# Indirect transfers sent in step with finished groups, and fewer gathered tiles added between stagings

## The chip, the cores and the metric

One NeuronCore of a Trainium2 chip runs the whole program. The metric is the device time of one execution in microseconds (us), shown as the median of several runs. TensorE (PE), VectorE (DVE), ScalarE (ACT), GpSimd (POOL) and SyncE (SP) run their own instruction streams and meet through semaphores; 16 DMA engines move data between the on-chip memory and HBM.

## The reference

The input x has 4 x 1024 tokens of width 128, in float32. Four layers follow, each on a normalized x and added to it:

```
x = x + attn_a(norm(x))      # encoder layer with random-feature attention, and its FFN
x = x + ffn(norm(x))         # mixture of experts, called stage m in the kernel
x = x + attn_b(norm(x))      # causal softmax attention, 16 heads of 8
x = x + ffn(norm(x))         # the same mixture of experts again, stage n

# ffn: 160 experts, 8 chosen for each token
probs = sigmoid(x @ router_w.T + expert_bias)
top_w, top_idx = top_k(probs, 8)
top_w = top_w / (sum(top_w) + 1e-9) * 2.5
h = silu(einsum('th,eih->eti', x, w_gate))        # inner width 64
routed = einsum('eti,ehi->th', h * combine, w_down)
out = routed + silu(x @ w_gate_shared.T) @ w_down_shared.T
```

## The kernel before

Tokens are handled in 32 tiles of 128 (`TILES`), in two halves of 16 tiles (`TPH`). A routing stage computes for each token its 8 experts, the weights `w8` and the eight slots `place` into which its row goes. Slots lie in HBM: `slots_in[h]` holds the rows of half h sorted by expert, `slots_out[h]` the experts' results. A *scatter* is one indirect DMA from GpSimd that writes the 128 rows of one tile for one of its 8 choices into `slots_in`; a half needs 16 x 8 = 128 of them. A *gather* is one indirect DMA that reads 128 result rows back for a tile and a choice; a half needs 128 as well. Each moves 128 rows of 512 bytes.

The slots of a half are cut into 72 groups of 4 x 128 slots (`HALF_GROUPS`): 40 static groups, in which each quarter belongs to a fixed expert, and 32 dynamic groups (`DYN_GROUPS`) for experts with more than 128 tokens. `group_order` puts 8 static groups first and then static and dynamic groups in turn, so that dynamic group d is number 9 + 2d of its half, counted from 0.

`experts` runs the halves one after the other. For each group SP loads the rows (`rows`, 4 buffers, 256 KB), PE turns them (`psX`), ACT copies them (`xT`), PE multiplies with the gate weights (`psH`), ACT applies silu (`hT`), PE multiplies with the down weights (`psY`), ACT copies the result to `y` and increments `y_ready`, and SP stores it to `slots_out` (`stored`, 4 semaphores). For dynamic groups VectorE copies the weights of the four experts from `wgd` to `staged_w` (4 buffers); `stage_weights(h, d)` waits until the down product of dynamic group d - 4 is done.

Beside that, GpSimd first sends the scatters of half 1 that are still missing: 64 in stage m, all 128 in stage n. SP loads the first rows of half 1 only when all 128 scatters of half 1 have landed. GpSimd then waits for these too and for all stores of half 0, and issues the 128 gathers of half 0 beside the groups of half 1. In stage n (`out` is given) it waits for all stores of half 1 and issues 128 more gathers; in stage m that second half is gathered later, in the attention stage b. `Gather.issue` writes into a ring of 4 tiles (`RING`): the first gather of tile i waits for `added` of tile i - 3, that is until tile i - 4 has been added. `Gather.add` on VectorE weighs the eight rows of a tile, sums them and adds them to x.

VectorE's program in `experts`: all 32 stagings of half 0; then those of half 1, with one tile added behind every second of them from d = 5 (14 tiles); then the rest, 2 tiles in m and 18 in n. The next stage (a layer normalization) starts when all engines have come through the block. In stage n SP stores each of the four batches of `out` when its 8 tiles are added.

Of the kernel before, what the change touches and what calls it, by code (L numbers as in the profile page):

```python
# [41 lines left out]
EXPERTS, TOPK, INTER = 160, 8, 64  # L42
ROUTED_SCALE = 2.5
HALVES = 2
GROUP = 4
TPH = TILES // HALVES
# [4 lines left out]
HALF_GROUPS = STATIC_GROUPS + DYN_GROUPS  # L51
# [9 lines left out]
COMBINES = len(COMBINE_STEPS)  # L61
DEEP = 4
STAGED = 4
RING = 4
PICKED = 32768.0
LATER_SLOTS = float(P * (EXPERTS - 1))
# [839 lines left out]
class Gather:  # L906


    def __init__(self, nc, G, first, m):
        self.nc, self.G, self.first, self.asked = nc, G, first, 0  # L910
        self.gathered = [m.sem(f"gathered{i}") for i in range(RING)]
        self.added, self.weighed = m.sem("added"), m.sem("weighed")

    def rows(self, i):
        r = i % RING
        return self.G.xs[r // 2][:, TOPK * (r % 2):TOPK * (r % 2 + 1), :]

    def issue(self, pool, count):
        for n in range(self.asked, self.asked + count):
            i, k = divmod(n, TOPK)  # L920
            t = self.first + i
            if k == 0 and i >= RING:
                pool.wait_ge(self.added, i - RING + 1)
            self.nc.gpsimd.indirect_dma_start(self.rows(i)[:, k, :], None, self.G.slots_out[t // TPH],  # L924
                                              bass.IndirectOffsetOnAxis(self.G.place[:, t, k:k + 1], 0)
                                              ).then_inc(self.gathered[i % RING], 16)
        self.asked += count

    def weigh(self, act, i):

        t, rows8 = self.first + i, self.rows(i)
        act.wait_ge(self.gathered[i % RING], 16 * TOPK * (i // RING + 1))
        for k in range(TOPK):
# [370 lines left out]
def experts(nc, stage, G, S, scatter, out=None):  # L1304
# [3 lines left out]
    with Memory(nc, stage) as m:  # L1308
        rows = m.sbuf("rows", [P, DEEP, GROUP, DM])
        xT = m.sbuf("xT", [P, 2, HALF])  # L1310
        staged_w = m.sbuf("staged_w", [P, STAGED, GROUP, INTER + DM])
        hT = m.sbuf("hT", [P, 2, GROUP // 2, P])
# [4 lines left out]
        gather = Gather(nc, G, 0, m)  # L1317
        flat = "p j d -> p (j d)"
        src, dst = ([s.rearrange("(g p j) d -> g p (j d)", p=P, j=GROUP) for s in slots] for slots in (G.slots_in, G.slots_out))
        order = group_order()  # L1320
        dynamic_at = [i for i, (_, d) in enumerate(order) if d is not None]
        rows_landed = [m.sem(f"rows_landed{i}") for i in range(DEEP)]
        stored = [m.sem(f"stored{i}") for i in range(DEEP)]
        x_turned, xT_ready, staged, up_done, hT_ready, down_done, y_ready, out_stored = (m.sem(n) for n in (
            "x_turned", "xT_ready", "staged", "up_done", "hT_ready", "down_done", "y_ready", "out_stored"))
        block = m.block()

        @block.sync
        def _(sp):
            def load(h, i):  # L1330
                n = h * HALF_GROUPS + i
                sp.dma_start(rows[:, n % DEEP, :, :].rearrange(flat), src[h][order[i][0]]).then_inc(rows_landed[n % DEEP], 16)

            def store(h, i):
                n = h * HALF_GROUPS + i
                sp.wait_ge(y_ready, n + 1)
                sp.dma_start(dst[h][order[i][0]], y[:, n % DEEP, :, :].rearrange(flat)).then_inc(stored[n % DEEP], 16)  # L1337

            for h in range(HALVES):
                sp.wait_ge(S.scattered[h], 16 * TPH * TOPK)  # L1340
                for i in range(DEEP):
                    load(h, i)
                for i in range(HALF_GROUPS):
                    if i + DEEP < HALF_GROUPS:
                        sp.wait_ge(x_turned, h * HALF_GROUPS + i + 1)
                        load(h, i + DEEP)
                    store(h, i)
            for s in stored:
                sp.wait_ge(s, 16 * HALVES * HALF_GROUPS // DEEP)
            if out is not None:  # L1350
                for b in range(BATCH):
                    sp.wait_ge(gather.added, TPB * (b + 1))
                    sp.dma_start(out[b].rearrange("(t p) d -> p t d", p=P), G.x[:, b, :, :]).then_inc(out_stored, 16)
                sp.wait_ge(out_stored, 16 * BATCH)

        @block.gpsimd
        def _(pool):
            scatter(TPH * TOPK - scatter.sent)
            pool.wait_ge(S.scattered[1], 16 * TPH * TOPK)
            for h in range(HALVES if out is not None else 1):  # L1360
                for s in stored:
                    pool.wait_ge(s, 16 * (h + 1) * HALF_GROUPS // DEEP)
                gather.issue(pool, TPH * TOPK)

        @block.tensor
        def _(pe):
# [8 lines left out]
            def up(n, g, d, ahead):  # L1375
# [7 lines left out]
                for j in range(GROUP):  # L1383
                    w = (staged_w[:, d % STAGED, j, :] if d is not None else G.wgd[:, GROUP * g + j, :])[:, 0:INTER]
                    last = nc.tensor.matmul(psH[INTER * (j % 2):INTER * (j % 2 + 1), n % 2, (j // 2) * P:(j // 2 + 1) * P], w,  # L1385
# [3 lines left out]
            def down(n, g, d):  # L1389
# [3 lines left out]
                for j in range(GROUP):  # L1393
                    part = slice(INTER * (j % 2), INTER * (j % 2 + 1))
                    w = (staged_w[part, d % STAGED, j, :] if d is not None else G.wgd[part, GROUP * g + j, :])[:, INTER:]
                    last = nc.tensor.matmul(psY[:, n % 2, j % 2, (j // 2) * DM:(j // 2 + 1) * DM], hT[part, n % 2, j // 2, :], w,  # L1396
# [46 lines left out]
        @block.vector  # L1443
        def _(dve):
            def stage_weights(h, d):
                _, e = nc.values_load_multi_w_load_instructions(
                    G.tile_expert[0:1, h, GROUP * d:GROUP * (d + 1)], engines=[mybir.EngineType.DVE], min_val=0, max_val=EXPERTS - 1,
                    skip_runtime_bounds_check_because="the plan clamps it to the last expert")
                if d >= STAGED:
                    dve.wait_ge(down_done, h * HALF_GROUPS + dynamic_at[d - STAGED] + 1)  # L1450
                elif h:
                    dve.wait_ge(down_done, (h - 1) * HALF_GROUPS + dynamic_at[DYN_GROUPS + d - STAGED] + 1)
                for j in range(GROUP):
                    last = nc.vector.tensor_copy(staged_w[:, d % STAGED, j, :],  # L1454
                                                 G.wgd[:].rearrange("p e i -> p (e i)")[:, bass.ds(e[j] * (INTER + DM), INTER + DM)])
                last.then_inc(staged, 1)

            for s in S.weights_landed:
                dve.wait_ge(s, 48)
            for d in range(DYN_GROUPS):  # L1460
                stage_weights(0, d)
            done = 0
            for d in range(DYN_GROUPS):
                stage_weights(1, d)
                if d % 2 and d >= STAGED:
                    gather.add(dve, done)
                    done += 1
            for i in range(done, TILES if out is not None else TPH):
                gather.add(dve, i)
# [621 lines left out]
```

## Time and profile before

| | |
|---|---|
| median of 3 runs | 2820.43 us (2817.4 to 2830.39) |
| profiled execution | 2827.83 us, its span 2826.1 us |
| mean granted TensorE clock | 0.821 |
| PE, DVE, ACT, POOL busy | 72%, 53%, 42%, 46% |
| stage m, first to last y | 984.6 to 1309.4 us |
| stage n, first to last y | 2320.4 to 2651.2 us |
| indirect transfers of POOL | 382.3 + 248.8 + 248.3 + 124.5 us busy, 1024 of them |

Times in rows count from the start of the span. A row of windows gives the stretch, its length, the busy time and (count) of PE, PEld, DVE, ACT and POOL, or of the one engine asked for, and then the granted TensorE clock as a share of 2.4 GHz, the mean busy share of the DMA engines and the GB/s that they moved. An engine's busy time says nothing of what it waits for: that is in the square brackets of a timeline row, as the idle time before the instruction and what ended it. "T" below is the end of the last y of a half, where the row of the last two y's gives their start and their time together.

### The profile page before, as it was taken

Reading aid. Unit: us, or ns where it says so; the run is one execution under the profiler, and the core shown is the slowest. Engines: PE = TensorE matmul, PEld = TensorE weight load, DVE = VectorE, ACT = ScalarE, POOL = GpSimd, SP = SyncE. Lnnn points to the kernel's source line nnn. Section 1 sums busy time; section 2 is a strip of 40 time slices with the busy share of each in tenths; the row PEclk is TensorE's granted clock in tenths of the full one; section 3 lists DMA queues with packets and bytes.
Section 4 is the critical chain, followed back from the end, with each engine's and each line's share of the span. In section 5 each row is a group of like instructions: output and inputs, shape, how many; then the busy total and the mean of one; then the engine's idle time right before and its main releaser. Section 6 shows DMA issues by size and latency. Waiting matters only on the chain. (4 is left out here: it accounts for less than half of the span.)

```text
span 2826.1 us, 41665 instructions
## 1 busy us (share of the span) xinstructions
PE 2030.6 (72%) x14049; PEld 1179.8 (42%) x14049; DVE 1504.3 (53%) x3977; ACT 1198.9 (42%) x2250; POOL 1301.9 (46%) x1345
## 2 busy tenths in 40 slices
PE   5896696597697489886788887439989658878400
PEld 3455355355355266554333332214344236655300
DVE  5567557657557511255666662847677361224322
ACT  0153253253253167664155555113556417756300
POOL 0032265365465470673144444002556327777676
PEclk9998798698698599998588885556899759989755
DMA  9500000000005887785412100061220389978521
GB/s 372 250 1 4 13 18 18 25 21 13 30 21 107 187 283 255 253 282 182 104 43 58 41 24 26 4 160 43 62 63 33 75 182 291 290 245 275 180 60 53
DMA packets 165150, 328.39 MB, mean 116 GB/s; under 512 B 32486, under 2 KB 48102, under 8 KB 160326
## 3 DMA queue, kind: packets, MB, share of 16 engines
q1 hardware_dynamic: 132172, 258.56, 30.4%
q0 software_dynamic: 32768, 67.17, 8.3%
q8 instruction: 114, 1.87, 0.3%
q14 instruction: 96, 0.79, 0.1%
HBM read 167.74 MB, written 157.48 MB: 115 GB/s over the span
## 5 line engine op out<-in xcount | busy, mean ns | idle before, releaser
L900 POOL DMA_INDIRECT slots_in<-g_xs,g_place x384 | 382.3, 996 | 307.9 <-ACT B_pT L1881 105.5
L924 POOL DMA_INDIRECT g_xs<-slots_out,g_place x256 | 248.8, 972 | 241.6 <-DMA slots_out<-m_y 83.9
L924 POOL DMA_INDIRECT r_xs<-slots_out,g_place x256 | 248.3, 970 | 102.5 <-issue 68.1
L1881 ACT ACTIVATE b_pT<-b_psE 128x512 f32<-128x512 f32 (+3 forms) x384 | 164.3, 492 | 175.8 <-PE b_psE L1774 174.6
L1903 DVE TENSOR_REDUCE B_peak<-B_psM 128x1 f32<-128x512 f32 (+3 forms) x384 | 189.9, 549 | 90.9 <-PE B_psM L1761 49.3
L1903 DVE TENSOR_REDUCE b_peak<-b_psM 128x1 f32<-128x512 f32 (+3 forms) x384 | 191.2, 550 | 81.4 <-PE b_psM L1761 52.0
L1881 ACT ACTIVATE B_pT<-B_psE 128x512 f32<-128x512 f32 (+3 forms) x384 | 161.9, 495 | 158.1 <-PE B_psE L1774 156.5
L1454 DVE COPY n_staged_w<-wgd 128x192 f32 x256 | 55.4, 278 | 229.9 <-PE n_psY L1396 226.9
L900 POOL DMA_INDIRECT slots_in<-r_xs,g_place x128 | 124.5, 973 | 113.4 <-POOLq L90 70.6
L1454 DVE COPY m_staged_w<-wgd 128x192 f32 x256 | 53.4, 269 | 227.8 <-PE m_psY L1396 224.5
L1756 PE MATMUL b_psM<-b_kS,b_qS 72*128 72x384 bf16 (+3 forms) x320 | 120.9, 391 | 44.3 <-DMA b_kS<-k_parts 21.0
L1756 PE MATMUL B_psM<-B_kS,B_qS 72*128 72x384 bf16 (+3 forms) x320 | 113.8, 371 | 48.4 <-DMA B_kS<-k_parts 40.0
L1372 PE MATMUL n_psX<-g_ident,n_rows 128*128 128x128 f32 x576 | 99.1, 297 | 59.0 <-DMA n_rows<-slots_in 58.0
L1372 PE MATMUL m_psX<-g_ident,m_rows 128*128 128x128 f32 x576 | 99.1, 297 | 55.0 <-DMA m_rows<-slots_in 54.3
L1417 ACT ACTIVATE n_xT<-n_psX 128x512 f32<-128x512 f32 x144 | 86.0, 597 | 118.3 <-PE n_psX L1372 118.3
L1417 ACT ACTIVATE m_xT<-m_psX 128x512 f32<-128x512 f32 x144 | 86.0, 597 | 107.2 <-PE m_psX L1372 107.2
L1774 PE MATMUL b_psE<-b_qS,b_kS 75*128 75x512 bf16 (+3 forms) x384 | 121.1, 393 | 11.6 <-ACT b_pT L1881 9.7
L1774 PE MATMUL B_psE<-B_qS,B_kS 75*128 75x512 bf16 (+3 forms) x384 | 110.9, 363 | 4.8 <-ACT B_pT L1881 2.8
L1786 PE MATMUL b_psV<-b_pT,b_vb 128*32 128x512 f32 (+3 forms) x768 | 105.0, 626 | 8.9 <-POOL b_pT L1728 8.6
L1786 PE MATMUL B_psV<-B_pT,B_vb 128*32 128x512 f32 (+3 forms) x768 | 90.6, 546 | 16.8 <-POOL B_pT L1728 16.5
L1372 PEld LDWEIGHTS n_psX<-g_ident,n_rows 128*128 128x128 f32 x576 | 63.4, 146 | 89.7 <-DMA n_rows<-slots_in 78.3
L464 PE MATMUL a__psA<-a_wk,a_xnT 128*128 128x512 f32 x128 | 67.8, 656 | 45.2 <-POOL a__v L425 45.2
(466 smaller groups left out, 4800.5 us busy)
## 6 DMA issues: line engine op xcount, KB each, us to landing
slots_in<-g_xs SPq DMA_DIRECT2D x36, 1024.0 KB
m_rows<-slots_in SPq DMA_DIRECT2D x144, 256.0 KB
slots_out<-m_y SPq DMA_DIRECT2D x144, 256.0 KB
n_rows<-slots_in SPq DMA_DIRECT2D x144, 256.0 KB
slots_out<-n_y SPq DMA_DIRECT2D x144, 256.0 KB
wgd<-in_w_downT SPq DMA_DIRECT2D x16, 1280.0 KB, 18.3
wgd<-in_w_gateT SPq DMA_DIRECT2D x8, 1280.0 KB, 20.2
slots_in<-g_xs,g_place POOLq DMA_INDIRECT x384, 2.2
```

The source lines that it names most:

```text
L464: last = nc.tensor.matmul(psA[:, w, :], xT[:, t * P:(t + 1) * P], wk[:, w * HALF:(w + 1) * HALF], start=True, stop=True)
L900: self.nc.gpsimd.indirect_dma_start(self.G.slots_in[self.h], bass.IndirectOffsetOnAxis(self.G.place[:, TPH * self.h + t, k:k + 1], 0), sel ...
L924: self.nc.gpsimd.indirect_dma_start(self.rows(i)[:, k, :], None, self.G.slots_out[t // TPH], bass.IndirectOffsetOnAxis(self.G.place[:, t, ...
L1372: last = nc.tensor.transpose(psX[:, n % 2, j * P:(j + 1) * P], rows[:, n % DEEP, j, :], G.ident[:])
L1417: nc.scalar.activation(xT[:, n % 2, :], psX[:, n % 2, :], ACT.Copy).then_inc(xT_ready, 1)
L1454: last = nc.vector.tensor_copy(staged_w[:, d % STAGED, j, :], G.wgd[:].rearrange("p e i -> p (e i)")[:, bass.ds(e[j] * (INTER + DM), INTER ...
L1756: last = nc.tensor.matmul(psM[:, bank, 0:edge], qS[0:STACK, g, h, qt * P:(qt + 1) * P], kS[0:STACK, g, h, kh * HALF:kh * HALF + edge], sta ...
L1774: nc.tensor.matmul(psE[:, j % BANKS, q0:HALF], kS[0:STACK + 3, g, h, kt * P:(kt + 1) * P], qS[0:STACK + 3, g, h, half * HALF + q0:(half + ...
L1786: last = nc.tensor.matmul(psV[32 * h:32 * h + 32, half, q0:HALF], vb[:, kt, g * HG + h, :], pT[:, e % KEPT, h, q0:HALF], start=(kt == 0), ...
L1881: nc.scalar.activation(pT[:, e % KEPT, h, q0:HALF], psE[:, j % BANKS, q0:HALF], ACT.Exp, scale=SCALE).then_inc(e_taken, 1)
L1903: nc.vector.reduce_max(to, psM[:, bank, 0:size], AX.X).then_inc(m_taken, 1)
```

## The change

GpSimd no longer sends its scatters and gathers without a pause. A helper `spaced` cuts them into bundles of 3; before the bundle that begins with number n it waits until (n / 3) x 2 groups of the running half have their y, at most 72. It is used for the scatters beside half 0 and for the gathers beside half 1. The final 128 gathers of stage n are sent as before. VectorE adds a gathered tile behind every third staging (d = 8, 11, ..., 29: 8 tiles) and leaves the rest, 8 in m and 24 in n, for the end of its program.

```diff
+SPACED, SPACING = 3, 2
...
         @block.gpsimd
         def _(pool):
-            scatter(TPH * TOPK - scatter.sent)
+            def spaced(issue, count, first):
+
+                for n in range(0, count, SPACED):
+                    done = min(n // SPACED * SPACING, HALF_GROUPS)
+                    if done:
+                        pool.wait_ge(y_ready, first + done)
+                    issue(min(SPACED, count - n))
+
+            spaced(scatter, TPH * TOPK - scatter.sent, 0)
             pool.wait_ge(S.scattered[1], 16 * TPH * TOPK)
-            for h in range(HALVES if out is not None else 1):
+            for s in stored:
+                pool.wait_ge(s, 16 * HALF_GROUPS // DEEP)
+            spaced(lambda count: gather.issue(pool, count), TPH * TOPK, HALF_GROUPS)
+            if out is not None:
                 for s in stored:
-                    pool.wait_ge(s, 16 * (h + 1) * HALF_GROUPS // DEEP)
+                    pool.wait_ge(s, 16 * HALVES * HALF_GROUPS // DEEP)
                 gather.issue(pool, TPH * TOPK)
...
             for d in range(DYN_GROUPS):
                 stage_weights(1, d)
-                if d % 2 and d >= STAGED:
+                if d % 3 == 2 and d >= 2 * STAGED:
                     gather.add(dve, done)
                     done += 1
```

## Rows read from the trace of the kernel before

**Rows 1.** The page: busy time of the engines, and VectorE's copies of staged weights.

```profile
PE 2030.6 (72%) x14049; PEld 1179.8 (42%) x14049; DVE 1504.3 (53%) x3977; ACT 1198.9 (42%) x2250; POOL 1301.9 (46%) x1345
...
L1454 DVE COPY m_staged_w<-wgd 128x192 f32 x256 | 53.4, 269 | 227.8 <-PE m_psY L1396 224.5
```

**Rows 2.** Stretches: m0 with scatters, m0 without, m1, n0, n1; busy, count, clock, DMA.

```profile
1004.00:1054.00 50.00, 45.07 (x442) 32.26 (x443) 9.62 (x44) 34.46 (x66) 38.10 (x40) 0.93 0.87 278
1060.00:1130.00 70.00, 64.56 (x684) 46.18 (x682) 13.03 (x68) 53.59 (x103) 0.00 (x0) 1.00 0.76 254
1160.00:1300.00 140.00, 117.87 (x1208) 83.19 (x1209) 65.28 (x184) 95.19 (x182) 107.09 (x109) 0.99 0.87 277
2330.00:2465.00 135.00, 121.14 (x1252) 85.80 (x1250) 25.50 (x118) 98.41 (x188) 99.57 (x103) 0.99 0.92 293
2495.00:2645.00 150.00, 128.33 (x1303) 90.51 (x1301) 66.94 (x187) 102.69 (x196) 114.94 (x116) 0.98 0.87 279
```

**Rows 3.** The same stretches, the y activation alone (0.597 us for a group).

```profile
1004.00:1054.00 50.00, 13.14 (x22) 0.93 0.87 278
1060.00:1130.00 70.00, 20.32 (x34) 1.00 0.76 254
1160.00:1300.00 140.00, 35.86 (x60) 0.99 0.87 277
2330.00:2465.00 135.00, 37.35 (x63) 0.99 0.92 293
2495.00:2645.00 150.00, 38.85 (x65) 0.98 0.87 279
```

**Rows 4.** Waits in 1160 to 1300, then in 1060 to 1130: total, times, longest.

```profile
PE m_psX L1372 <- DMA m_rows<-slots_in: 19.2, 29, 2.4
...
PE m_psX L1372 <- DMA m_rows<-slots_in: 4.0, 5, 1.4
```

**Rows 5.** Timelines of ACT, SP and POOL, end of n0: start, length, instruction, idle before.

```profile
2467.28 0.60 ACT L1429 ACTIVATE n_y<-n_psY 128x512 f32<-128x512 f32 x1
...
2469.21 0.60 ACT L1429 ACTIVATE n_y<-n_psY 128x512 f32<-128x512 f32 x1
...
2470.55 1.15 ACT L1429 ACTIVATE n_y<-n_psY 128x512 f32<-128x512 f32 x2 [0.26 <-PE n_psY L1396]
...
2478.86 4.20 SPq L1332 DMA_DIRECT2D n_rows<-slots_in  x5
...
2476.61 0.97 POOL L900 DMA_INDIRECT slots_in<-r_xs,g_place  x1 [0.30 <-issue]
2479.10 1.00 POOL L924 DMA_INDIRECT g_xs<-slots_out,g_place  x1 [1.53 <-DMA slots_in<-r_xs,g_place]
```

**Rows 6.** Timelines of ACT and POOL, end of n1 and of the kernel.

```profile
2650.63 1.15 ACT L1429 ACTIVATE n_y<-n_psY 128x512 f32<-128x512 f32 x2 [0.26 <-PE n_psY L1396]
...
2654.77 0.95 POOL L924 DMA_INDIRECT g_xs<-slots_out,g_place  x1 [9.41 <-DMA slots_out<-n_y]
...
2815.03 0.95 POOL L924 DMA_INDIRECT r_xs<-slots_out,g_place  x1 [0.30 <-issue]
```

**Rows 7.** Timelines of ACT, POOL and VectorE, end of m1 and the next stage.

```profile
1308.87 1.15 ACT L1429 ACTIVATE m_y<-m_psY 128x512 f32<-128x512 f32 x2 [0.26 <-PE m_psY L1396]
...
1303.43 0.95 POOL L924 DMA_INDIRECT r_xs<-slots_out,g_place  x1 [0.30 <-issue]
...
1306.34 1.23 DVE L944 TENSOR_TENSOR r_xs<-r_xs,g_w 128x1024 f32<-128x1024 f32 x1 [4.54 <-DMA r_xs<-slots_out,g_place]
...
1309.27 0.29 DVE L949 TENSOR_TENSOR g_x<-g_x,r_xs 128x128 f32<-128x128 f32 x1
1313.85 3.19 DVE L150 BATCH_NORM_STATS2 b_stats<-g_x 128x6 f32<-128x128 f32 x16 [4.29 <-PEq L90]
```

**Rows 8.** Stretches in which the first groups of n1 and of n0 run.

```profile
2485.00:2490.00 5.00, 4.32 (x29) 3.03 (x29) 0.00 (x0) 1.96 (x4) 3.78 (x5) 0.50 0.32 94
...
2315.00:2320.00 5.00, 4.31 (x28) 3.07 (x24) 0.00 (x0) 1.96 (x4) 3.78 (x5) 0.50 0.35 111
```

## The prediction

> **What bounds the kernel now.** I read the page first, then the windows of the expert stages, then their ends instruction by instruction. TensorE, the busiest engine, is busy 72% of the span [rows 1], so no engine bounds the whole; the change touches only the two expert stages, m and n, each with two halves of 72 groups, called m0, m1, n0, n1 here. In a stretch of m0 in which GpSimd sends nothing, ScalarE finishes groups at 70 us / (20.32/0.597) = 2.06 us each [rows 2, 3]. With gathers beside, m1 takes 140/(35.86/0.597) = 2.33 us and n1 150/(38.85/0.597) = 2.31 us; n0 with scatters takes 135/(37.35/0.597) = 2.16 us. The DMA share goes from 0.76 to 0.87 to 0.92 with them [rows 2], and TensorE's wait for loaded rows from 4.0 us in 70 to 19.2 us in 140 [rows 4]. So the stages are bound by TensorE's chain, with row loads added where the indirect transfers crowd them.
>
> GpSimd is just as near to being a bound. Before, one transfer costs it 0.97 + 0.30 us = 1.27 us [rows 5]; 128 of them cost 162 us, about what 72 groups take (72 x 2.25 = 162). In n0 it is even a little late: the last scatter starts at 2476.61 while the last y ended at 2471.70, and the loads of n1 (2478.86) wait for it [rows 5]. In n1 it waits 9.4 us for the stores and then runs 128 more gathers to the end, (2815.03 - 2654.77)/127 = 1.26 us each [rows 6]. That tail is serial: every microsecond by which its start moves is a microsecond of the kernel.
>
> **The change part by part.** (1) *The rate.* Three transfers (3.8 us of GpSimd) are allowed per two groups (4.3 to 4.7 us). The sent number per group falls from 109/60.1 = 1.81 (m1), 116/65.1 = 1.78 (n1), 103/62.6 = 1.65 (n0) [rows 2, 3] to 1.5. But 72 groups then allow only 108 transfers: the bundle with n = 108 asks for min(108/3 x 2, 72) = 72 groups. The other 20 of 128 start when the experts of that half are through. m0 has only 64 left to send, its last gate is group 42, and they are spread inside the half: nothing.
>
> (2) *End of n0.* Let T be the end of the last y. The last y's come quickly: group 70's ends at T - 1.9, and GpSimd's bundle for gate 70 takes 3.8 us, so the 20 start at T + 1.9. The last starts at T + 1.9 + 19 x 1.27 = T + 26.0, and the loads follow 2.25 us behind its start as they do now (2476.61 to 2478.86) [rows 5]: T + 28.3. Now it is 2478.86 - 2471.70 = T + 7.2. **+21.1 us**, all on the path, since PE, ACT and the loads have nothing else.
>
> (3) *Added tiles.* VectorE adds 8 tiles (d = 8, 11, ..., 29) among the stagings in place of 14. The ring holds 4 tiles, so gather n = 96 (tile 12) waits for the ninth add, which now stands behind the staging of d = 31, and that waits for group 64's down, about T - 1.9 - 6 x 2.25 - 0.6 = T - 16. Behind it 4 copies of 0.27 us [rows 1] and an add of 3.2 us (1306.34 to 1309.56 [rows 7]): free at about T - 11.5, where gate 64 alone would be T - 15.4. Four bundles without a pause from there end at T + 3.7, so the 20 start 2 us later than in n0.
>
> (4) *End of m1.* The last of the 20 starts at T + 3.7 + 19 x 1.26 = T + 27.6. Its add starts 2.9 us later (1303.43 to 1306.34) and takes 3.2: T + 33.7. The next stage's first VectorE work needs all adds. It now starts at 1313.85, T + 3.8 with T = 1310.02: 4.3 us behind the last add, 3.8 behind the last y, whose store also has to land [rows 7]. Behind an add alone it is between 0 and 4.3 us; I take 1.7, since the store is the longer way: T + 35.4. **+31.6 us.** Now all gathers start by 1303.43 and the add ends before T: that cover is what goes.
>
> (5) *End of n1.* The 20 start at T + 3.7 and the final 128 follow at T + 3.7 + 20 x 1.26 = T + 28.9; now they start at 2654.77 with T = 2651.78, T + 3.0 [rows 6]. The stores that they wait for now have landed long before. **+25.9 us.** Behind the start nothing changes: the same 128 gathers, each tile's add in the shadow of the next tile's.
>
> (6) *What pacing gives back.* Fewer transfers beside the groups: by T 105 in m1 and n1 for 128, 107 in n0 for 124. By the slope between the rows, (2.33 - 2.06)/1.81 = 0.15 and (2.31 - 2.06)/1.78 = 0.14 us per gather, 0.10/1.65 = 0.06 us per scatter: 23 x 0.15 + 23 x 0.14 + 17 x 0.06 = 7.7 us. If bytes per second were the limit instead, a group's 524 KB and 66 KB per transfer at 277 to 293 GB/s: (524 + 1.5 x 66)/279 = 2.23 us and the like, some 6 + 5 + 3 = 14 us. No row shows a pace of 1.5 beside a group, so the bounds are nothing (no slope in this region) and a return to the 2.06 us of the free stretch, 72 x (0.27 + 0.25 + 0.10) = 45 us. I take 10 us, near the slope, because 1.5 is nearer to the 1.8 of the rows than to none.
>
> The Trainium skill's page "DMA: Bandwidth & Descriptors" (Specifications) gives an HBM limit of about 358 GB/s for a core. By it the 277 to 293 GB/s of these stretches are no ceiling, and pacing would give nothing back: the sum would be +79. The rows disagree as far as groups do slow down well below that figure, at a DMA share of 0.87 to 0.92, but the page speaks against a large gain [rows 2].
>
> (7) *Nothing.* GpSimd's added waits are hidden while it stays ahead: it has 0.5 to 0.9 us to spare per bundle. Behind each of its waits only its own transfers stand. The longer idle of TensorE at the end of n0 costs no clock: already after the 7 us of now the granted clock is 0.50 when n1's first group runs, as at the start of n0, after a long idle [rows 8]. VectorE's six fewer adds beside the stagings free nothing (its copies wait for TensorE).
>
> Sum: 21.1 + 31.6 + 25.9 - 10 = **+69 us**. On the profiled execution (2827.83 us, span 2826.1) that is 2897; it lies 7.4 us above the median of the three runs (2820.43), so the median I forecast is **2890 us**.
>
> **The rivals.** *Relief.* The crowding stems from bunched transfers, and any pause lets the row loads through: all halves go at 2.06 us. For it: the row waits nearly vanish without transfers [rows 4]. Against: at 1.5 per group five sixths of the load stays, and the bundles come back to back. 2820.4 + 78.6 - 45 = 2854.
> *Other side, floor.* Loads landing always in time let the groups run at TensorE's own beat, 1.93 us between two y's [rows 5]. Then m1, n1, n0 gain 72 x (0.40 + 0.38 + 0.23) = 73 us and m0 its 42 paced groups x (50/(13.14/0.597) - 1.93 = 0.34) = 14 us: 2820.4 + 78.6 - 87 = 2812, not slower. It decides from 79/258 = 0.3 us a group on. Against it: even the stretch with no transfers at all ran at 2.06.
> *Lag.* Each wait costs GpSimd more than the spare time (1 us: 4.8 us a bundle against 4.5), it falls behind the gates by 36 x 0.3 = 10 us a half, and more than 20 are left: 2890 + 30 = 2920. Against: released by a landed transfer, it started 0.25 us after the loads released by the same one [rows 5].
> *It doesn't do it.* The gates never hold GpSimd and the 20 find cover. The gate of 72 can't be passed early, and no engine works beside the leftovers; only if the count of groups were reached long before T could it be, 2820.
>
> **How the numbers follow.** Forecast 0.76, relief 0.10, floor 0.03, lag 0.08, no effect 0.03. The forecast's own range, (6) from nothing to 20 us and a few us of spread between runs, is 2877 to 2902. The whole range takes in relief and half the way to lag: 2856 to 2907. A measurement of this kernel tells about 0.5% from no change; floor and no effect both may fall within that: faster 0.03, same 0.04, slower 0.93.
>
> **What would show it.** POOL in n0: 108 scatters by T in threes, then 20 at 1.27 us with PE idle about 28 us. In m1 20 to 22 gathers after the last y and first VectorE work of the next stage about 35 us behind it. In n1 about 148 gathers behind the last y instead of 128. Groups at 2.25 to 2.3 us (m1, n1) and 2.13 to 2.15 us (n0). Wrong if groups drop to 2.1 us or below, or if fewer than 15 transfers stand behind T.

## The result and the profile after

The changed kernel took 2900.02 us (median of 10 runs, 2890.12 to 2918.27), the kernel before 2825.09 us beside it (median of 10): a ratio of 1.0263, 95% interval 1.0233 to 1.0293. It is slower, by about 75 us between medians where 69 were forecast. The profiled execution has a span of 2894.5 us, 68.4 more than before, and that difference can be laid out piece by piece.

| piece, from the timelines | before | after | difference |
|---|---|---|---|
| m0, first loads to last y | 162.5 | 157.7 | -4.8 |
| m1, the same | 173.0 | 166.4 | -6.6 |
| last y of m1 to next stage's first VectorE work | 3.8 | 37.8 | +33.9 |
| n0, first loads to last y | 162.1 | 159.1 | -3.0 |
| last y of n0 to first loads of n1 | 7.2 | 31.4 | +24.3 |
| n1, first loads to last y | 172.9 | 167.8 | -5.1 |
| last y of n1 to first of the last 128 gathers | 3.0 | 31.2 | +28.2 |
| everything else | | | +1.5 |

The page's first row shows nothing of it: the engines do the same work in a longer span, and only GpSimd's share falls by a point.

```profile
PE 2025.3 (70%) x14049; PEld 1181.6 (41%) x14049; DVE 1505.8 (52%) x3977; ACT 1199.6 (41%) x2250; POOL 1308.0 (45%) x1345
```

Windows of the changed kernel in m1, n0 and n1, with the columns of [rows 2]; the fifth busy time, with its count, is POOL's.

```profile
1155.00:1285.00 130.00, 112.11 (x1166) 79.02 (x1166) 47.96 (x153) 91.74 (x175) 83.56 (x85) 1.00 0.87 279
2350.00:2480.00 130.00, 117.76 (x1234) 83.38 (x1230) 23.79 (x112) 97.06 (x185) 89.78 (x93) 1.00 0.94 296
2545.00:2680.00 135.00, 118.38 (x1212) 83.30 (x1212) 50.93 (x159) 95.65 (x182) 90.19 (x88) 0.99 0.88 280
```

The same windows, the y activation alone, as in [rows 3].

```profile
1155.00:1285.00 130.00, 34.67 (x58) 1.00 0.87 279
2350.00:2480.00 130.00, 36.94 (x62) 1.00 0.94 296
2545.00:2680.00 135.00, 36.36 (x61) 0.99 0.88 280
```

A group takes 130/(34.67/0.597) = 2.24 us in m1, 2.10 in n0 and 2.22 in n1, where [rows 2, 3] gave 2.33, 2.16 and 2.31, and 1.46, 1.50 and 1.44 transfers go with it. The DMA share hardly moves. The count of bytes agrees: a group's own 524 KB and its transfers' 66 KB each make (524 + 1.46 x 66)/2.24 = 277 GB/s in m1, and (524 + 1.81 x 66)/2.33 = 276 GB/s before. Fewer transfers and faster groups cancel there.

Timelines of the changed kernel at the end of n0, which answer to [rows 5]: ACT's last y, then POOL, then SP's loads.

```profile
2491.64 1.15 ACT L1441 ACTIVATE n_y<-n_psY 128x512 f32<-128x512 f32 x2 [0.26 <-PE n_psY L1408]
...
2491.17 0.97 POOL L901 DMA_INDIRECT slots_in<-r_xs,g_place  x1 [1.34 <-ACT n_y L1441]
2492.45 0.97 POOL L901 DMA_INDIRECT slots_in<-r_xs,g_place  x1 [0.30 <-issue]
...
2500.08 0.97 POOL L901 DMA_INDIRECT slots_in<-r_xs,g_place  x1 [0.30 <-issue]
2504.14 0.96 POOL L901 DMA_INDIRECT slots_in<-r_xs,g_place  x1 [3.10 <-issue]
...
2521.96 0.97 POOL L901 DMA_INDIRECT slots_in<-r_xs,g_place  x1 [0.30 <-issue]
...
2524.21 4.12 SPq L1333 DMA_DIRECT2D n_rows<-slots_in  x5
```

The bundle for gate 70 starts at 2491.17, T - 1.6, and the 20 of gate 72 follow it one after the other, with nothing beside them, until 2521.96. The loads come 2.25 us behind the last one's start, as before. One pause of 3.10 us stands among the 20; it is not a wait for a group.

The end of m1, which answers to [rows 7]: ACT, POOL, VectorE.

```profile
1298.13 1.15 ACT L1441 ACTIVATE m_y<-m_psY 128x512 f32<-128x512 f32 x2 [0.26 <-PE m_psY L1408]
...
1287.33 1.56 POOL L925 DMA_INDIRECT r_xs<-slots_out,g_place  x1 [0.30 <-issue]
1289.19 0.96 POOL L925 DMA_INDIRECT g_xs<-slots_out,g_place  x1 [0.30 <-issue]
1290.46 1.57 POOL L925 DMA_INDIRECT g_xs<-slots_out,g_place  x1 [0.30 <-issue]
...
1300.48 0.94 POOL L925 DMA_INDIRECT g_xs<-slots_out,g_place  x1 [0.30 <-issue]
...
1329.79 0.94 POOL L925 DMA_INDIRECT r_xs<-slots_out,g_place  x1 [0.30 <-issue]
...
1283.71 1.22 DVE L945 TENSOR_TENSOR g_xs<-g_xs,g_w 128x1024 f32<-128x1024 f32 x1
...
1332.27 1.23 DVE L945 TENSOR_TENSOR r_xs<-r_xs,g_w 128x1024 f32<-128x1024 f32 x1 [6.65 <-DMA r_xs<-slots_out,g_place]
...
1335.20 0.29 DVE L950 TENSOR_TENSOR g_x<-g_x,r_xs 128x128 f32<-128x128 f32 x1
1337.04 3.19 DVE L151 BATCH_NORM_STATS2 b_stats<-g_x 128x6 f32<-128x128 f32 x16 [1.54 <-PEq L91]
```

24 gathers start behind T = 1299.28. VectorE's ninth add starts at 1283.71, T - 15.6, about where it was put, but GpSimd was held before that: at the first gathers of tiles 8 to 11 (64, 72, 80 and 88), each time by an add and not by a gate, last at gather 88:

```profile
1278.41 0.94 POOL L925 DMA_INDIRECT r_xs<-slots_out,g_place  x1 [3.99 <-DVE g_x L950]
```

From there it runs without a stop, 40 gathers to the end of the 128, and while VectorE's four adds in a row run, some of them take 1.56 us instead of 0.94: the 40 start 1.32 us apart on average, not 1.26.

The end of n1, which answers to [rows 6]: ACT, POOL.

```profile
2690.88 1.15 ACT L1441 ACTIVATE n_y<-n_psY 128x512 f32<-128x512 f32 x2 [0.26 <-PE n_psY L1408]
...
2669.39 0.95 POOL L925 DMA_INDIRECT r_xs<-slots_out,g_place  x1 [3.09 <-DVE g_x L950]
...
2723.27 0.96 POOL L925 DMA_INDIRECT g_xs<-slots_out,g_place  x1 [0.30 <-issue]
...
2883.43 0.95 POOL L925 DMA_INDIRECT r_xs<-slots_out,g_place  x1 [0.30 <-issue]
```

The second row is gather 88 again: held by an add of VectorE, after which GpSimd never stops: the last 128 gathers begin at 2723.27 and take (2883.43 - 2723.27)/127 = 1.26 us each, as in [rows 6].

### The profile page after: what moved, and what is told of

The parts are those of the page before. It is cut to its first block and busy times, and to the rows that moved or that the text cites. A ratio compares the mean times of both kernels' runs of the same rounds, so it can differ in the third digit from the quotient of the medians.

```text
span 2894.5 us, 41673 instructions
## 1 busy us (share of the span) xinstructions
PE 2025.3 (70%) x14049; PEld 1181.6 (41%) x14049; DVE 1505.8 (52%) x3977; ACT 1199.6 (41%) x2250; POOL 1308.0 (45%) x1345
## 5 line engine op out<-in xcount | busy, mean ns | idle before, releaser
L1915 DVE TENSOR_REDUCE B_peak<-B_psM 128x1 f32<-128x512 f32 (+3 forms) x384 | 191.2, 550 | 92.3 <-PE B_psM L1773 50.5
L1893 ACT ACTIVATE B_pT<-B_psE 128x512 f32<-128x512 f32 (+3 forms) x384 | 161.8, 495 | 163.6 <-PE B_psE L1786 162.8
L1768 PE MATMUL b_psM<-b_kS,b_qS 72*128 72x384 bf16 (+3 forms) x320 | 120.7, 390 | 44.2 <-DMA b_kS<-k_parts 21.1
L1786 PE MATMUL b_psE<-b_qS,b_kS 75*128 75x512 bf16 (+3 forms) x384 | 119.7, 387 | 15.1 <-ACT b_pT L1893 13.1
L1798 PE MATMUL B_psV<-B_pT,B_vb 128*32 128x512 f32 (+3 forms) x768 | 88.3, 534 | 16.7 <-POOL B_pT L1740 16.4
```

The source lines that it names most:

```text
L1768: last = nc.tensor.matmul(psM[:, bank, 0:edge], qS[0:STACK, g, h, qt * P:(qt + 1) * P], kS[0:STACK, g, h, kh * HALF:kh * HALF + edge], sta ...
L1786: nc.tensor.matmul(psE[:, j % BANKS, q0:HALF], kS[0:STACK + 3, g, h, kt * P:(kt + 1) * P], qS[0:STACK + 3, g, h, half * HALF + q0:(half + ...
L1798: last = nc.tensor.matmul(psV[32 * h:32 * h + 32, half, q0:HALF], vb[:, kt, g * HG + h, :], pT[:, e % KEPT, h, q0:HALF], start=(kt == 0), ...
L1893: nc.scalar.activation(pT[:, e % KEPT, h, q0:HALF], psE[:, j % BANKS, q0:HALF], ACT.Exp, scale=SCALE).then_inc(e_taken, 1)
L1915: nc.vector.reduce_max(to, psM[:, bank, 0:size], AX.X).then_inc(m_taken, 1)
```

## The experiments

The theory to test is the prediction's: transfers that run behind the last y cost their full 1.27 us, and those taken away from beside the groups give back about an eighth of that or less. Each ratio is to runs of the kernel before on the same chip.

**Only the scatters paced.** The changed kernel without its other two parts.

```diff
-            spaced(lambda count: gather.issue(pool, count), TPH * TOPK, HALF_GROUPS)
+            gather.issue(pool, TPH * TOPK)
-                if d % 3 == 2 and d >= 2 * STAGED:
+                if d % 2 and d >= STAGED:
```

> Only the scatters (m0 and n0) are paced; gathers and added tiles are as before the change. Theory (transfers that pacing pushes behind the last y run with nothing beside them): the loads of n1 start 31 us behind the last y of n0 instead of 7 (+24), m0 is about 5 us and n0 about 3 us shorter than before, m1 and n1 are as before; 16 us slower than before. Rival (the cost lies in the gathers alone, the end of n0 being covered): within 3 us of before or some us faster.

Measured: ratio 1.012 (1.0049 to 1.0191, which is 14 to 54 us), span 2846.3 us, 20.2 over before. The loads of n1 start 31.45 us behind the last y, m1's and n1's ends are as before (T + 3.83, T + 3.01), m0 took 157.2 and n0 160.7 us. The rival is out: nothing covers the end of n0. The 3 us pause is there again. The kernel before has one of 4.42 us, at T - 13. It cost time there as well: in n0 GpSimd stops nowhere else and the loads of n1 wait for its last scatter, so some 4 of the 7.15 us between the last y and the loads of n1 are this pause. Timeline of POOL, kernel before:

```profile
2458.73 0.97 POOL L900 DMA_INDIRECT slots_in<-r_xs,g_place  x1 [4.42 <-issue]
```

**Only VectorE's rule for the adds.** No pacing at all.

```diff
-            spaced(scatter, TPH * TOPK - scatter.sent, 0)
+            scatter(TPH * TOPK - scatter.sent)
-            spaced(lambda count: gather.issue(pool, count), TPH * TOPK, HALF_GROUPS)
+            gather.issue(pool, TPH * TOPK)
```

> No pacing at all; only VectorE's rule for added tiles is the changed one (8 tiles among the stagings instead of 14). Theory (the ring of 4 tiles holds gather 96 until the ninth tile is added, behind the last staging, about 11 us before the last y): 22 to 24 gathers stand behind the last y of m1 and n1 though nothing paces them, +31 and +26 us, some 5 to 7 us given back: 50 us slower than before. Rival (VectorE's adds are hidden and the ring never waits): no change. Together with the run of paced gathers: if both cost 45 to 50 alone and the changed kernel costs about the same plus the scatters' share, the two parts of the change pay the same price, not the sum.

Measured: ratio 1.0223 (1.0156 to 1.029), span 2876.6, 50.5 over before. Behind the last y of m1 stand 24 gathers and the next stage's first VectorE work comes at T + 38.0; in n1 the last 128 start at T + 28.9. These are nearly the ends of the changed kernel (37.8 and 31.2), with no gate in the program. The row that shows the cause is POOL's, of that kernel in m1; the last y ended at 1302.81:

```profile
1281.32 0.94 POOL L925 DMA_INDIRECT r_xs<-slots_out,g_place  x1 [3.65 <-DVE g_x L950]
```

Gather 88, the first of tile 11, waits until the eighth add (tile 7, behind the staging of d = 29) has freed its buffer, 21.5 us before T; the last of the 40 gathers from there starts 52.2 us later, at T + 30.7. The ninth add then comes just in time. So the ring makes this tail, though by the add ahead of the one that I had named. With the scatters alone, 20.2 + 50.5 = 70.7 us between spans, against 68.4 for the whole change: pacing the gathers adds next to nothing to what the late adds already cost. That is read from one profiled execution of each kernel. The ratios (1.2% and 2.23%, together some 98 us, known to about 28, against 75) allow it and do not show it by themselves; the ends of the halves do.

**One more tile among the stagings,** no pacing: the kernel before with d = 5, 8, ..., 29, so that the ninth add is behind d = 29.

```diff
-                if d % 2 and d >= STAGED:
+                if d % 3 == 2 and d >= STAGED:
```

> No pacing; VectorE adds a tile behind every third staging from d = 5 on (9 tiles among the stagings, where the run with late adds alone had 8). Theory (the ring lets gather 96 start when the ninth tile is added; this is now behind the staging of d = 29, about 20 us before the last y): the tail starts 8 to 9 us earlier than with 8 adds: next stage's first VectorE work at T + 27 to 30 instead of T + 38, the last 128 gathers from T + 20 instead of T + 29; about 33 us slower than before. Rival (the tail comes from back-to-back adds that slow the gathers near the end, not from the ring): within 3 us of the run with 8 adds, 50 us slower than before.

Measured: ratio 1.014 (1.0104 to 1.0175), 17 gathers behind the last y of m1, next stage at T + 27.9, last 128 from T + 21.7. GpSimd is held at the first gather of each tile from tile 6 on (m1), for the last time at gather 96: the ninth add lets it go at T - 20.5, and it has 32 left from there instead of 40. One tile more in VectorE's loop moved the tail by 10 and 7 us: the ring is the cause, the rival is out.

**Only the gathers paced,** scatters and adds as before.

```diff
-            spaced(scatter, TPH * TOPK - scatter.sent, 0)
+            scatter(TPH * TOPK - scatter.sent)
-                if d % 3 == 2 and d >= 2 * STAGED:
+                if d % 2 and d >= STAGED:
```

> Only the gathers beside m1 and n1 are paced; scatters and added tiles are as before the change. Theory: 20 gathers stand behind the last y in m1 and in n1, the next stage's first VectorE work comes 33 us behind the last y of m1 (now 3.8), the last 128 gathers start 27 us behind that of n1 (now 3.0), each half is 5 us shorter: 44 us slower than before. Rival (the tail comes from the tiles that VectorE adds late, pacing alone costs nothing): under 10 us slower. Rival (the changed kernel's 1.56 us gathers beside VectorE's adds are what lengthens its tail): the gathers in the last 15 us before the last y take 0.95 us here and the 20 start within 2 us of it.

**The changed kernel with the old rule for the adds.**

```diff
-                if d % 3 == 2 and d >= 2 * STAGED:
+                if d % 2 and d >= STAGED:
```

> The changed kernel with VectorE's old rule for added tiles (14 among the stagings). Theory: the pacing alone makes the tail, the late adds only 4 to 5 gathers more a stage: 62 us slower than before, 7 to 10 us faster than the changed kernel. Rival (the ring, through the late adds, makes the tail): no more than 20 us slower than before.

Both expectations missed, by far: 44 and 62 us slower were expected, and by the ratios it is 102 and 130. Measured: 1.0361 (1.0306 to 1.0417) and 1.0461 (1.0403 to 1.0519), spans 2921.8 and 2950.1. The ends are as expected (21 gathers behind T, next stage at T + 33.1 and T + 33.3, last 128 from T + 27.4 in both), but m1 and n1 did not get 5 us shorter: they took 194.0 and 190.0 us in the first kernel, and 191.9 and 190.8 in the second. The waits of the second kernel in m1 (total, times, longest) name a loop:

```profile
...
DVE g_xs L945 <- DMA g_xs<-slots_out,g_place: 46.2, 5, 16.3
POOL g_xs L925 <- ACT m_y L1441: 43.3, 16, 12.3
...
PE m_psH L1397 <- DVE m_staged_w L1466: 24.4, 4, 9.7
```

Its timeline of VectorE shows one turn of it:

```profile
1295.62 1.66 DVE L1466 COPY m_staged_w<-wgd 128x192 f32 x8 [0.23 <-issue]
1311.20 1.23 DVE L945 TENSOR_TENSOR g_xs<-g_xs,g_w 128x1024 f32<-128x1024 f32 x1 [13.93 <-DMA g_xs<-slots_out,g_place]
```

VectorE stands at an add and waits 13.9 us for a tile; the next staged weights are behind it in its program, PE waits for these, no y comes, and GpSimd's gate, which counts y's, stays shut with that tile's gathers behind it. By its count a tile i is complete at about group 5.3 i + 5 (its last gather is number 8 i + 7, and the gates allow 1.5 a group), while the old rule wants it at group 4 i + 12: from about i = 5 on VectorE waits, and longer with each tile. In the end the loop closes: TensorE waits for staged weights four times, 24.4 us together in m1 and 23.5 in n1. The first kernel shows the same, 24.0 and 23.3; no kernel but these two has such a wait. So the rule d % 3 belongs to the pacing: it costs a tail by itself, and without it the pacing makes each of the two halves some 20 us longer, in exchange for slightly shorter tails.

**One transfer per group,** tiles added at d % 4 == 3.

```diff
-SPACED, SPACING = 3, 2
+SPACED, SPACING = 1, 1
-                if d % 3 == 2 and d >= 2 * STAGED:
+                if d % 4 == 3 and d >= 7:
```

> The changed kernel with one transfer per group (SPACED, SPACING = 1, 1) instead of three per two, and tiles added behind every fourth staging (d = 7, 11, ..., 31), since gathers arrive more slowly. 72 of 128 transfers run beside the groups and 56 behind the last y. Theory (each transfer costs its 1.26 us behind the last y and gives back some 0.15 us beside the groups, gathers, or 0.06, scatters): loads of n1 at T + 75, next stage's first VectorE work at T + 77 in m1, the last 128 gathers from T + 71 in n1; halves from load to last y about 159 us in n0 and 164 to 165 in m1 and n1; about 190 us slower than before. Rival (relief: any lighter pace lets the groups run as if alone): m1 and n1 at 157 to 159 us, and no further gain could come from fewer transfers; about 175 us slower.

**None beside the groups.**

```diff
-SPACED, SPACING = 3, 2
+SPACED, SPACING = 1, 72
-                if d % 3 == 2 and d >= 2 * STAGED:
+                if False:
```

> The changed kernel with every indirect transfer but the first held back until the half's 72 groups are done, and no tile added among the stagings: m1, n0 and n1 run without transfers beside, m0 as well. Theory (time of a half falls in proportion to the gathers beside it, 0.13 to 0.17 us each, from 171 to 172 us with 128 and 163 us with 72): m1 and n1 take 152 to 156 us from load to last y. Rival (relief is complete well before that): they stay at 160 to 163 us. For n0 the same question with scatters: 0.06 us each gives 154 to 155 us; no effect gives 160 to 162. The tails: 127 transfers at 1.25 to 1.27 us behind the last y, loads of n1 at T + 165, next stage behind m1 at T + 167, the last 128 gathers from T + 162; together about 2820 + 158 + 163 + 159 - 40 = 3260 us.

Measured: 1.0684 (1.0646 to 1.0723) and 1.1808 (1.1748 to 1.1869). The tails were where they were expected in the first (T + 76.1, T + 77.3, T + 72.1) and in the second (T + 165.9, T + 165.0, T + 160.5); what was missed is m0 in the second, whose 64 scatters also moved behind its groups (80.8 us to the loads of m1). The median is 77 us above the expected total. Windows of the second kernel in m1, n0 and n1, first all engines, then y alone:

```profile
1215.00:1345.00 130.00, 122.75 (x1269) 87.61 (x1268) 20.84 (x108) 99.97 (x190) 0.00 (x0) 0.98 0.78 250
2555.00:2685.00 130.00, 122.21 (x1288) 87.43 (x1288) 22.38 (x116) 101.44 (x194) 0.00 (x0) 1.00 0.81 261
2870.00:3000.00 130.00, 123.64 (x1293) 88.43 (x1289) 21.52 (x112) 101.66 (x193) 0.00 (x0) 0.99 0.80 258
```

```profile
1215.00:1345.00 130.00, 37.52 (x63) 0.98 0.78 250
2555.00:2685.00 130.00, 38.23 (x64) 1.00 0.81 261
2870.00:3000.00 130.00, 38.83 (x65) 0.99 0.80 258
```

POOL is empty and a group takes 2.00 to 2.07 us in all three. TensorE's wait for loaded rows in m1 goes with it: 19.2 us in a stretch of 140 before [rows 4], 15.0 in 130 with the changed kernel and 3.8 in 130 here (first the changed kernel, 1155 to 1285, then this one, 1215 to 1345):

```profile
PE m_psX L1384 <- DMA m_rows<-slots_in: 15.0, 25, 1.5
...
PE m_psX L1384 <- DMA m_rows<-slots_in: 3.8, 8, 1.2
```

From first loads to last y, over all profiled kernels without the loop of waits; the last two columns give TensorE's wait for rows between the first and the last y:

| gathers started by T | m1 | n1 | row waits, m1 | row waits, n1 |
|---|---|---|---|---|
| 128 (kernel before, only the scatters paced, both with early scatters) | 169.1 to 174.1 | 171.2 to 172.9 | 18.8 to 23.8 | 19.4 to 20.5 |
| 111, held by the ring (one more tile added) | 168.1 | 167.3 | 18.2 | 16.7 |
| 104 to 106, held by the ring (late adds alone) | 168.8 | 170.5 | 18.2 | 19.9 |
| 103 to 105, bundles of 12 | 166.7 | 171.6 | 16.2 | 18.7 |
| 104, the changed kernel | 166.4 | 167.8 | 17.2 | 14.9 |
| 72 | 163.6 | 162.7 | 13.1 | 12.9 |
| 1 | 153.1 | 152.0 | 4.7 | 3.5 |

That is near a straight line, (171.9 - 152.6)/128 = 0.15 us for a gather, and 16 of the 19 us between its ends are TensorE's wait for rows. The rival of a complete relief is out: the last 72 gathers are worth 10 us, as much each as the first. The adds that moved along with the gathers are not what is priced here: outside the loop TensorE never waited for staged weights. Single values lie up to 3 us off the line, those of kernels that are alike in m1 included, so the changed kernel's own two are no measure of what pacing gave back. For scatters it is (162.4 - 152.4)/128 = 0.08 us, but n0 with 72 of them took 163.0, with 107 or so 159.1 to 165.2 and with all 160.9 to 165.2, so between those nothing can be read.

**Coarse bundles.**

```diff
-SPACED, SPACING = 3, 2
+SPACED, SPACING = 12, 8
```

> The changed kernel with the same average pace in coarse bundles: 12 transfers per 8 groups. Theory (only the number of transfers beside the groups matters, not how they are bunched): m1 and n1 take 166 to 168 us from load to last y as in the changed kernel, the leftovers are the same 20 to 24, the total within 5 us of the changed kernel. Rival (relief by small bundles with pauses between): the halves go back to 171 to 173 us and the total is about 10 to 15 us above the changed kernel.

Measured: 1.0272 (1.0229 to 1.0314), as the changed kernel; m1 took 166.7 us, as there, but n1 171.6, as expected by the rival. The total leans to the theory but is known to some 12 us, n1 speaks against it: not settled within 4 us a half.

**Scatters sent earlier.** The kernel before; 10 scatters of the last half go out in the routing stage ahead.

```diff
+            if early:
+                pool.wait_ge(placed, 1)
+                early(10)
...
                 order_weights(w)
+                if w == 0 and early:
+                    dve.sem_inc(placed, 1)
...
-            experts(nc, "n", G, S["n"], Scatter(nc, G, S["n"], 1, G.xs[1]), out)
+            experts(nc, "n", G, S["n"], last, out)
```

> The kernel before with one thing moved: 10 of the 128 scatters of the last half are sent in the routing stage ahead of stage n, as soon as the slots of its first 8 tiles are known, instead of in the expert stage. Theory (GpSimd is the bound at the end of n0 by about 7 us): the loads of n1 start 0.4 us behind the last y of n0 instead of 7.2, n0 itself takes about 161 us, the routing stage is no longer: 7 us (0.25%) faster than before, the only direction in which moving transfers pays. Rival (the 10 scatters only make the routing stage longer, by 3 us or more, or n0's groups slow down): no change.

And the same with `early(6)`:

> As the run with 10 early scatters, with 6: they last 7.6 us and fit beside VectorE's last 10 us of the routing stage. Theory (GpSimd is the bound at the end of n0; the 10 cost back what they won because the routing stage waited 3.9 us for them): n1's loads start under 1.5 us behind the last y of n0, n0's first loads start within 1 us of VectorE's end, 5 to 6 us (0.2%) faster than before, which these runs can hardly resolve; the gap is what to read. Rival (n0's groups slow down by as much as the gap closes): n0 takes 165 us or more, no gain.

Measured: 0.9995 (0.9972 to 1.0019) and 1.0004 (0.9981 to 1.0027). In both the loads of n1 start 0.40 us behind the last y instead of 7.16. With 10 the routing stage waited for GpSimd (first loads 4.8 us behind VectorE's last work, 0.9 with 6) and n0 took 165.2 us; with 6 neither (163.1). The 0.2% that the second should bring is smaller than its interval. So no version beat the kernel before by an amount that was measured; that GpSimd is what n1's loads wait for there is shown, what that wait is worth is not. Timeline of SP in the kernel with 6, whose last y ended at 2470.84:

```profile
2471.24 1.91 SPq L1338 DMA_DIRECT2D n_rows<-slots_in  x4
```

## Why the prediction was right, step by step

The direction and the places of all three costs were right, and so was the kind of cost: transfers that have nothing to run beside. The size is near: costs 86.4 us for 78.6, given back 19.5 for 10, and +68.4 between the profiled spans for +69. That this last pair agrees to 1 us is luck, since 7.8 us more cost and 9.5 more given back cancel; the medians lie 75 us apart. Lucky too is that the gates, which the prediction made responsible for the tails of m1 and n1, and the ring, which binds there, make tails of nearly the same length, see (3).

(1) *The rate* is 1.50 per group in n0, as forecast, and 1.46 and 1.44 in m1 and n1, where the ring holds it a little lower. Groups took 2.24 and 2.22 us (named: 2.25 to 2.3) and 2.10 in n0 (2.13 to 2.15). So n0 came to the edge of what the prediction called a sign of being wrong, 2.1 us or below; the half as a whole took 159.1 us, where kernels with all scatters beside it took 160.9 to 165.2.

(2) *End of n0:* +24.3 for +21.1. The 20 are 20 and begin 2.2 us behind T for 1.9; what is missing is a pause of GpSimd of about 3 us among them. In the kernel before it lay at 2458.73, and I had no row of it. The T + 7.2 of that kernel, read from the trace, holds such a pause; the T + 28.3 forecast, added up at 1.27 us a transfer, leaves it out. That is 2.8 of the 3.2 us.

(3) *Added tiles:* the place of the ninth add was right (start at T - 15.6; the step's numbers give T - 14.9), but it is not the one that binds. An add behind every third staging frees 8 buffers per 6 groups, 1.33 a group, less than the gates' 1.5, so from tile 8 on every tile waits for the ring; the last such wait, at gather 88, leaves 40 gathers from about T - 21 on. That they reach gather 96 at about T - 11, where the step put it, is chance. The step also missed how the parts of the change hang together. I took the ring as an extra of 2 us on the gates' tail; the runs show that it makes the whole tail by itself (T + 38.0 without any gate), so that undoing the pacing of the gathers would have saved almost nothing. The gates with the old adds make one too (T + 33.1), so either is enough, and in the changed kernel the ring is the one that binds.

(4) and (5) *Ends of m1 and n1:* +33.9 for +31.6 and +28.2 for +25.9. 24 gathers stood behind T for 20 and a bit, for the ring's reason in (3) and since some gathers took 1.56 us; the 1.7 us put behind the last add was 1.54.

(6) *What pacing gives back:* 19.5 us for 10 in the profiled pair, but most of the difference can't be put down to pacing. m0's 4.8 is not the pacing's, since kernels that leave m0's scatters unpaced took 157.6 to 162.5 us there, and n0's 3.0 lies within the same sort of spread. For m1 and n1, 6.6 and 5.1 us stand against 3.5 and 3.2 by the slope; against the mean of the unpaced kernels it is 5.3 and 4.3, and over the three kernels with 103 to 106 gathers by T it is 171.9 - 168.6 = 3.3 us a half, what the slope says. The slope itself, 0.15, held down to no gathers at all. The Trainium skill's page "DMA: Bandwidth & Descriptors" (Specifications) has about 358 GB/s as the HBM limit of a core. By that ceiling alone 250 to 296 GB/s would show no slope; here there is one, and the measurement decides.

(7) *"VectorE's six fewer adds beside the stagings free nothing"* was wrong, though the sum didn't suffer: with the gathers paced, the old adds lead to a loop of waits that cost 56 us (spans of 2950.1 against 2894.5). The sum took the change as a whole; had it been asked for the part alone, it would have named the wrong sign, as the expectation for that run did. The added waits themselves were free: behind a gate that held GpSimd, its next transfer started 0.27 to 0.28 us (once 0.35) after the end of the y, where 0.30 lies between two transfers anyway. The longer idle of TensorE cost nothing either, as the step said: the granted clock is 0.50 when n1's first group runs and 0.91 five us later (0.50 and 0.89 before), and the tenth y of n1 ends 30.3 us behind the first loads, for 31.5 before.

The rivals: relief and floor are out by the halves' times (19 us or more would have come back in m1), and no effect is out by the 20 and 24 transfers behind T. Lag is true in small: GpSimd came to T 4 gathers late in m1 and n1, but through the ring that VectorE's adds free, not through the price of a wait.

## What to carry to other kernels

Before pacing an engine, add up its work: here GpSimd needed 128 x 1.27 = 162 us in a stretch of 162 us, so any pause went one for one behind the end, while the groups gave back an eighth of it (0.15 of 1.26 us). A gate that counts another engine's progress must be followed round: if what it holds back is waited for by something that this progress needs, the gate makes a loop. And where two parts of a change make work late at the same place, their costs do not add, so undoing one of them shows little.

## What was not expected of the hardware

- The price of a gather beside the groups is even, 0.15 us from 128 down to none, while the DMA share only goes from 0.87 to 0.78 to 0.80.
- Some of GpSimd's gathers take 1.2 to 2.0 us instead of 0.94. In the twelve profiled executions there are 153 of 6144 above 1.2 us, and all overlap an add of VectorE; 152 of them run across the step from its multiplication of 128x1024 to its first addition of 128x512. None of the 617 that ran beside a copy of staged weights alone took so long. This is overlap in time; no run separated the two, so the cause is not shown.
- GpSimd makes a pause once in the scatters of n0, that no event explains. It stands ahead of the 114th scatter of that block's program in all twelve profiled executions, also where 6 or 10 scatters were sent earlier: it is tied to a place in the program, not to a time. It takes 3.1 us where the scatters are paced and 3.6 to 4.9 where they are not. A second one, of 3.1 us, stands at one place in an earlier stage in all of them. Whether it is the loading of its instructions was not tested.
